# Scale factors, a norm and the shared squares reordered in the opening of an attention and expert kernel

### What is the reference?

```python
q = einsum('oc,bct->bot', Wq, layernorm(x)) + bq      # k and v from ctx
dot = einsum('bhdt,bhds->bhts', q, k) / sqrt(16)
x = x + einsum('bhts,bhds->bhdt', softmax(mask(dot)), v)
h = layernorm(x)
x = x + sigmoid(h @ shared_gate.T) * (h @ shared_up.T) @ shared_down.T + top2_of_8_experts(h)
```

### Which lines change?

- `weight_norms`: VectorE adds the two halves of the squared weights, and the column sums take 4 matmuls instead of 8. The squares of the biases move to GpSimd, ahead of the sums. The query factor loses its own chain on GpSimd; for batch 0, `balance` computes the query and the key factor in one chain over four columns.
- `balance` of batch 1: ScalarE's squares of the context stand ahead of unit 1's projections; their sum on TensorE and all behind it come after unit 1, between the first scores.
- `split_shared`: the squares come after unit 1, their sum between scores of the first group, the three float16 copies among later work, and the subtractions later in GpSimd's queue.
- `WARM` goes from (3, 1) to (2, 1).

```diff
--- before.py
+++ after.py
@@ -33,7 +33,8 @@
 NK = 55
 IT = 1 / 8
 WHOLE = 2
-WARM = (3, 1)
+HALVES = (-0.5, -0.45, -0.4)
+WARM = (2, 1)
 SPLIT = ((-0.08, 0.19), (0.01, 0.39), (0.05, 0.43), (0.24, 0.31), (0.35, 0.4))
 
 IW = (128, 128, 96)
@@ -130,6 +131,7 @@
         CH = [big[:, o:o + 2048].bitcast(HF).rearrange("p (r k t) -> p r k t", r=2, k=2) for o in (21888, 15360)]
         SQA = few[:, 0:4].rearrange("p (a k) -> p a k", a=2)
         NQK, BB, PW, IQ, KN = few[:, 4:8], few[:, 8:12], few[:, 12:16], few[:, 16:18], few[:, 18:20]
+        IK = few[:, 16:20]
         COL = few[:, 20:36].rearrange("p (a k) -> p a k", a=2)
         mhalf = sb("mhalf", [128, 4], F32)
         MX = sb("MX", [128, 2, 16], F32)
@@ -265,10 +267,10 @@
             tv = -1 - .25 * IT if w == 1 else w - 2 + 0.65 * IT
             mring += [(tv, ("v", w, 0)), (tv + (.1 if w == 1 else 1.0499999999999998) * IT, ("v", w, 1))]
         mring.append((-3 + 3.6 * IT, ("w",)))
-        mring.append((-1.26, ("z",)))
+        mring.append((-1 + 1.2 * IT, ("z",)))
         mring.append((.5537, ("wz",)))
         for b in range(B):
-            mring.append((2 * b - 3 + 3.7 * IT if b == 0 else 2 * b - 4 + 5.8 * IT, ("f", b)))
+            mring.append((2 * b - 3 + 3.7 * IT if b == 0 else -1 + .3 * IT if b == 1 else 2 * b - 4 + 5.8 * IT, ("f", b)))
         ring.sort()
         mring.sort()
         zi = {name: i for i, (_, name) in enumerate(ring)}
@@ -523,31 +525,32 @@
             act.at(-15, squares)
 
             def mm(e):
-                e.wait_ge(s["sw2"], 1)
+                e.wait_ge(s["sw2"], 2)
                 e.wait_ge(s["oo"], 1)
                 for i in range(2):
                     for o in range(2):
-                        for kt in range(2):
-                            ins = e.matmul(PS[:, bank, 2 * i + o:2 * i + o + 1], SQW[:, i, kt, 128 * o:128 * o + 128],
-                                           OO[:, 0:1], start=(kt == 0), stop=(kt == 1))
+                        ins = e.matmul(PS[:, bank, 2 * i + o:2 * i + o + 1], SQW[:, i, 0, 128 * o:128 * o + 128],
+                                       OO[:, 0:1], start=True, stop=True)
                 ins.then_inc(s["mp"], 1)
             pe.at(when_at[name], mm)
+
+            def halves(e):
+                e.wait_ge(s["sw2"], 1)
+                e.tensor_tensor(SQW[:, :, 0, :], SQW[:, :, 0, :], SQW[:, :, 1, :], ALU.add).then_inc(s["sw2"], 1)
+            dve.at(when_at[name] + DA - .001, halves)
+
+            def biases(e):
+                e.wait_ge(s["w"], 32)
+                pch.step(e, e.tensor_tensor(BB, bqkc[:, :], bqkc[:, :], ALU.mult))
+                e.tensor_scalar(BB[:, 0:2], BB[:, 0:2], 1 / 8, None, ALU.mult)
+                pch.step(e, e.tensor_scalar(BB[:, 2:4], BB[:, 2:4], 512.0, None, ALU.mult))
+            pool.at(when_at[name] - .001, biases)
 
             def fetch(e):
                 e.wait_ge(s["mp"], yi[name] + 1)
                 dch.step(e, e.tensor_copy(NQK, PS[:, bank, 0:4]))
-                e.tensor_tensor(BB, bqkc[:, :], bqkc[:, :], ALU.mult)
-                e.tensor_scalar(NQK[:, 0:2], NQK[:, 0:2], 131072.0, None, ALU.mult).then_inc(s["mc"], 1)
+                e.tensor_scalar(IQ, PS[:, bank, 0:2], 32.0, None, ALU.mult).then_inc(s["mc"], 1)
             dve.at(when_at[name] + DA, fetch)
-
-            def base_q(e):
-                e.wait_ge(s["mc"], yi[name] + 1)
-                pch.step(e, e.tensor_scalar(BB, BB, 512.0, None, ALU.mult))
-                pch.step(e, e.tensor_tensor(IQ, NQK[:, 0:2], BB[:, 0:2], ALU.add))
-                pch.step(e, e.tensor_scalar(IQ, IQ, 1e-30, None, ALU.max))
-                pch.step(e, e.tensor_tensor(IQ, IQ, PW[:, 0:2], ALU.pow))
-                pch.step(e, e.tensor_scalar(IQ, IQ, 8.0, None, ALU.mult))
-            pool.at(when_at[name] + .3 * IT, base_q)
 
         def split_weights():
             name = ("wz",)
@@ -677,7 +680,7 @@
                         ins.then_inc(s["sqa"], 1)
                 return f
             for kt in range(2):
-                act.at(-14 if b == 0 else when_at[name] - 1.2 * IT if b == 1 else 2 * b - 4 + (-0.13, 0.05)[kt], squares(kt))
+                act.at(-14 if b == 0 else -1.95 if b == 1 else 2 * b - 4 + (-0.13, 0.05)[kt], squares(kt))
 
             def mm(e):
                 take_bank(e, name)
@@ -706,9 +709,10 @@
                 if b >= WHOLE:
                     e.tensor_tensor(CS[:, b % 2:b % 2 + 1], CV[:, b % 2:b % 2 + 1], mhalf[:, 0:1], ALU.pow)\
                         .then_inc(s["cs"], 1)
-                pch.step(e, e.tensor_tensor(KN, KN, BB[:, 2:4], ALU.add))
-                pch.step(e, e.tensor_scalar(KN, KN, 1e-30, None, ALU.max))
-                pch.step(e, e.tensor_tensor(KN, KN, PW[:, 2:4], ALU.pow))
+                k, c = (KN, slice(2, 4)) if b else (IK, slice(0, 4))
+                pch.step(e, e.tensor_tensor(k, k, BB[:, c], ALU.add))
+                pch.step(e, e.tensor_scalar(k, k, 1e-30, None, ALU.max))
+                pch.step(e, e.tensor_tensor(k, k, PW[:, c], ALU.pow))
                 e.tensor_tensor(r8, KN, IQ, ALU.mult).then_inc(s["krd"], 1)
             pool.at(when_at[name] + .31 * IT, ratio)
 
@@ -759,7 +763,7 @@
                 for i, (v, o, _, _) in enumerate(cells):
                     ins = e.activation(o, v, ACT.Square, accum_out=ZS[:, i:i + 1])
                 ins.then_inc(s["zq"], 1)
-            act.at(-1.9, squares)
+            act.at(-1.0, squares)
 
             def mm(e):
                 take_bank(e, name)
@@ -780,17 +784,23 @@
                 for i, (_, _, _, size) in enumerate(cells):
                     ins = e.tensor_scalar(ZC[:, i:i + 1], ZC[:, i:i + 1], size, None, ALU.mult)
                 ins.then_inc(s["zf"], 1)
-            pool.at(when_at[name] + .4 * IT, factor)
+            pool.at(when_at[name] + .1 * IT, factor)
 
             def upper(e):
                 e.wait_ge(s["zf"], 1)
                 for i, (v, _, _, _) in enumerate(cells):
                     ins = e.activation(v, v, ACT.Identity, scale=ZC[:, i:i + 1])
                 ins.then_inc(s["zt"], 1)
-                e.wait_ge(s["zt"], 1)
-                for v, o in full:
+            act.at(-.95, upper)
+
+            def halves(m):
+                def f(e):
+                    e.wait_ge(s["zt"], 1)
+                    v, o = full[m]
                     e.activation(o, v, ACT.Copy).then_inc(s["zh"], 1)
-            act.at(-.95, upper)
+                act.at(HALVES[m], f)
+            for m in range(3):
+                halves(m)
 
             def lower(m):
                 def f(e):
@@ -799,7 +809,7 @@
                         e.wait_ge(s["nm"], 1)
                     n = sizes[m]
                     e.tensor_tensor(outs[m][:, n:2 * n], STG[m], outs[m][:, 0:n], ALU.subtract).then_inc(s["sw"], 1)
-                pool.at(-.9, f)
+                pool.at(-.4 + .001 * m, f)
             for m in range(3):
                 lower(m)
```

### Where does the old version spend its time?

The page is one execution under the profiler, slowest core; times in us unless marked ns, Lnnn a source line. Parts: engine busy times, 40 slices in busy tenths (PEclk is TensorE's granted clock), DMA queues, the critical chain, the costliest instruction groups (busy, mean ns, idle before and its releaser), DMA issues.

```text
span 653.7 us, 12535 instructions
## 1 busy us (share of the span) xinstructions
PE 607.9 (93%) x4082; PEld 259.4 (40%) x4082; DVE 507.0 (78%) x982; ACT 472.2 (72%) x662; POOL 364.0 (56%) x497
## 2 busy tenths in 40 slices
PE   4799989999999999999999999889999899999988
PEld 4544333333333333333333332224554466666533
DVE  2489899999999999999999999855437734454577
ACT  3654899899899899899898879984432266667511
POOL 5558554684684684684684463051642577777510
PEclk9899999999999999999999999999999999999999
DMA  8642335545436436444333342124797333333278
GB/s 289 210 136 73 103 112 148 145 130 150 144 98 184 141 101 186 137 149 133 109 117 119 108 127 80 36 65 121 177 222 169 81 89 105 101 103 100 89 234 305
DMA packets 64990, 88.66 MB, mean 136 GB/s; under 512 B 12624, under 2 KB 45264, under 8 KB 63904
## 3 DMA queue, kind: packets, MB, share of 16 engines
q1 hardware_dynamic: 60032, 68.72, 34.1%
q0 software_dynamic: 4896, 19.14, 12.0%
HBM read 63.75 MB, written 32.74 MB: 148 GB/s over the span
## 4 chain that ended last, share of the span: by engine, by line
PE 72%; DVE 10%; issue 7%; ACT 5%; POOL 3%; DMA 2%; SPq 1%; ACTq 0%; POOLq 0%; DVEq 0%
PE PS L1080 17%; PE PS L983 11%; PE PS L1052 8%; DVE MX L993 7%; PE PS L1764 7%; PE PS L1303 6%; PE PS L842 5%; PE PS L1575 4%; PE PS L1827 3%; ACT E L1066 2%; PE PS L837 2%; PE PS L988 1%; PE PS L930 1%; POOL E L1360 1%; PE PS L1722 1%
## 5 line engine op out<-in xcount | busy, mean ns | idle before, releaser
L993 DVE TENSOR_REDUCE MX<-PS 128x1 f32<-128x512 f32 x512 | 323.2, 684 | 17.2 <-PE PS L983 15.3
L1066 ACT ACTIVATE E<-PS 128x1024 f32<-128x1024 f32 x256 | 253.5, 1020 | 32.7 <-PE PS L1052 28.6
L983 PE MATMUL PS<-BIG 53*128 53x512 f16 x512 | 128.7, 384 | 12.2 <-DVE MX L993 10.6
L1080 PE MATMUL PS<-E,BIG 128*32 128x512 f32 x1024 | 136.4, 605 | 2.0 <-ACT E L1066 2.0
L1052 PE MATMUL PS<-BIG 55*128 55x512 f16 x512 | 101.3, 382 | 8.2 <-ACT E L1066 3.5
L876 POOL TENSOR_TENSOR ML<-BIG,ML 128x512 f32<-128x512 f32 x30 | 38.3, 1276 | 102.8 <-ACT BIG L852 102.6
L983 PEld LDWEIGHTS PS<-BIG 53*128 53x128 f16 x512 | 34.4, 93 | 134.0 <-DVE MX L993 120.1
L1786 DVE SCALAR_TENSOR_TENSOR E<-WP,PS 128x352 bf16<-128x352 f32 x39 | 20.3, 522 | 51.8 <-ACT WP L1776 51.8
L1764 PE MATMUL PS<-BIG,CT 128*128 x312 | 54.2, 318 | 0.5 <-issue 0.5
L852 ACT ACTIVATE BIG<-PS,BIG 128x256 f32<-128x256 f32 x64 | 35.7, 560 | 25.7 <-PE PS L837 14.3
L1052 PEld LDWEIGHTS PS<-BIG 55*128 55x128 f16 x512 | 26.3, 94 | 49.1 <-ACT E L1066 19.3
(11 more groups left out here) (262 smaller groups left out, 925.4 us busy)
## 6 DMA issues: line engine op xcount, KB each, us to landing
scr_parts<-WP SPq DMA_DIRECT2D x96, 128.0 KB
BIG<-scr_parts SPq DMA_DIRECT2D x64, 192.0 KB
BIG<-in_we POOLq DMA_DIRECT2D x8, 1088.0 KB, 15.0
scr_u<-ML SPq DMA_DIRECT2D x32, 256.0 KB, 2.9
X<-in_x SPq DMA_DIRECT2D x8, 512.0 KB, 6.8
CT<-in_ctx SPq DMA_DIRECT2D x8, 512.0 KB, 4.0
ML<-scr_u SPq DMA_DIRECT2D x16, 256.0 KB
ML<-scr_recs SPq DMA_DIRECT2D x16, 256.0 KB
```

The costliest lines, as they stand in the source:

```text
L983: e.matmul(PS[:, yi[name] % 3, :], QK[rows, qb(u), 0, j0 + jj, 128 * tt:128 * tt + 128], QK[rows, qb(u), 1, j0 + jj, :], start=True, stop= ...
L993: e.tensor_reduce(MX[:, g % 2, c:c + 1], PS[:, yi[name] % 3, :], AX.X, ALU.max)\
L1066: e.activation(E[:, st, 2 * jj:2 * jj + 2, :], PS[:, slot(name):slot(name) + 2, :], ACT.Exp, scale=1 / 1024).then_inc(s["rc"], 1)
L1080: ins = e.matmul(PS[32 * hh:32 * hh + 32, AVB, :], VT[:, b % 2, st, 4 * (g % 4) + hh, :], E[:, st, hh, :], start=(st == 0), stop=(st == 3))
```

### How long did it take before?

| | before |
|---|---|
| time, median of 3 runs | 660.84 us (658.09 to 663.87) |
| profiled execution, its own time | 655.75 us |
| its span | 653.7 us |
| TensorE busy | 607.9 us (93%) |
| VectorE busy | 507.0 us (78%) |
| ScalarE busy | 472.2 us (72%) |
| GpSimd busy | 364.0 us (56%) |
| TensorE busy, 0 to 60 us | 36.4 of 60 us |

### What was expected?

It took the opening stretch to be bound by a chain, not an engine. Gains of 2.2 + 1.2 less 2.0 gave 1.4 us, up to 3.4, likeliest 2.8: 658.0 us, with 653.5 to 661.5 holding it 8 times in 10.

### Did it help?

Run time went up by 1.6%.

| | before | with the change |
|---|---|---|
| time, median of 10 runs | 658.25 us (655.64 to 663.87) | 671.15 us (664.71 to 674.84) |
| ratio to before | | 1.0158, 95% interval 1.0109 to 1.0207 |
| profiled execution | 655.75 us | 672.67 us |
| span | 653.7 us | 670.7 us |
| mean granted clock of TensorE | 0.992 | 0.962 |

The kernel is slower by 1.1 to 2.1%, where 658.0 us was forecast. (In all comparisons here executions more than 1.5% above the fastest of the same kernel are left out.) One correction to the table ahead of the prediction: TensorE was busy for 46.4 of the first 60 us, not 36.4.

A forecast was written before the change was run, and what follows sets the result against it.

The forecast's parts named there:

- six or seven of them at half speed give back about 2 us: First scores: the low clock falls on six or seven of them while TensorE waits some 5 us, costing about 2 us.
- strongest way to end slower: First group: clock low through all sixteen scores, shared weights' split late, about 664 us; slower by over 1% given 0.05.
- The sum: Whole opening stretch: 2.2 + 1.2 - 2.0 = 1.4 us gained, up to 3.4 if the clock holds, likeliest 2.8.
- The scores start at 31.8 us: Start of the first scores: near 31.8 us rather than 34.03, set by the first unit's key loads, 2.2 us gained.
- The factor chain saves 1.1 us: Scale factors: GpSimd's query chain goes and the joint chain starts near 12.95 us, leaving 1.1 us.
- the halved column sums gain nothing: Before the scale factors: sums halve from 3.57 to about 1.8 us but still end near 11.9, gaining nothing.
- A product less is worth 0.12 us a step: Scores of the first group: each dummy product costs 0.12 us, so sixteen fewer give 1.9 us, 1.2 in the sum.
- The gain reaches the end: Stages after the 32 scores: they should only shift, so the opening's likeliest gain of 2.8 us carries through.

### Why was the prediction wrong?

**Main cause.** The change let TensorE finish the second unit's projections early, so that it stood idle for 8.3 us directly ahead of the first scores. Its granted clock fell to 0.50 (1.2 GHz) in that time and did not come back for the next 46 us: what followed were scores with two constant products behind each (matmuls whose result isn't used), and not a run of back-to-back matmuls. All TensorE work from the first score to the first exponential ran at about half speed, and that exponential started 15.6 us later, where the whole span grew by 17.0 us. With 72 constant products in the idle stretch the clock stayed at 1.00 and the kernel took 659.31 us, level with 658.29 before, instead of 671.15. With 40 products behind the idle stretch, ahead of the first score, the clock returned after some 4 us and the kernel took 663.85 us. An idle stretch of 5.9 us put at the same place in the kernel before, with none of the change, gave a ratio of 1.0232.

**The step that failed: "six or seven of them at half speed give back about 2 us".** The forecast saw the wait (some 5 us, measured 8.3) and that the low clock would fall on the scores. It gave no reason for the number of six or seven. At the measured 1.07 us a step that is about 7 us, which is what the low clock lasted in the kernel before (26.7 to 33.5 us), where projections ran back to back behind the idle stretch. With scores behind it the low clock lasted 46 us, over all 32 scores of the first unit. Nor was the price of one step right: it grew by 0.43 us, from 0.64 to 1.07, so seven would have cost 3 us. The first exponential started 15.6 us later; against a forecast cost of 2 us that is nearly the whole miss. The forecast also named a clock that stays low through the first group as its strongest way to end slower, but priced that at 664 us, with 0.05 for any end slower by over 1%. It stopped at sixteen scores, and gave fewer products as one of two reasons, the longer idle time as the other. The number of products is not the reason: the change with three products again took 674.62 us, its clock back after some 24 us, and the kernel before with two products a score kept its full clock.

**The sum.** The terms of the forecast add up to a gain of 1.4 us, or 3.4 if the clock holds; it took 2.8 as likeliest without a reason for leaning that way. It started from 660.84 us, the median of three executions, where ten gave 658.25. Both are small beside the miss of 13 us.

**The scores start at 31.8 us: missed.** They started at 34.27 us, no earlier than before (34.03). The forecast moved the last load, issued at 30.12 us before, by the 1.1 us by which the factors come earlier, and gave it some 2 us to land. It was issued at 30.99 us and took 3.1. The store of the key parts went out at 22.91 us, 0.37 later than before, though the parts were ready at 21.77: it stands in SyncE's queue behind the stores of the mask rows, which ended at 20.48, and behind that of the query parts. From the last piece of that store 5.8 us passed until the first load of keys could go. With the new factor chain alone the store started 0.35 us earlier than before, and the last load still went 0.18 later, so an earlier store is no earlier load here; why it lands no earlier is open. All that TensorE gained ahead of the loads, it waited.

**The factor chain saves 1.1 us: near.** Alone it brought the first evacuation from 16.95 to 16.02 us, 0.93 us; in the trace of the whole change, where the weights arrived later (their second square started at 8.61 us, before at 7.49), 0.57. That the halved column sums gain nothing held, as VectorE's addition came after its earlier work. But the forecast counted the gain as part of the end, and alone it changed nothing in seven of ten executions (ratio 0.9992, 0.9964 to 1.002), as the loads take over. The other three took 669 to 675 us at mean clocks of 0.962 to 0.974, so this part alone may lose the clock at times.

**A product less is worth 0.12 us a step: right.** At full clock the step was 0.64 us instead of 0.75, which is 0.11 us, and this edit alone in the kernel before gave a ratio of 0.9955 (0.9929 to 0.998), the only gain of the two parts that were run alone.

**The gain reaches the end: not even at full clock.** With the clock kept up by 72 products the first exponential came 1.4 us earlier and the last only 0.4. In that trace GpSimd's subtractions for the shared weights waited for ScalarE's copy until 48.43 us (47.00 before), and the third unit's split behind them came 1.45 us later. That this took the gain away is read from the chain and not tested.

### What carries over to other kernels?

Before moving dense matmul work forward, ask what the engine does between it and the next work: if the next work hangs on a load, time saved becomes idle time, and the clock can be lost for much longer than the wait. Read the granted clock beside the busy share, and price a low clock by the work that follows it, with each kind of work on its own. Where an idle stretch can't be avoided ahead of thin, mixed work, a few microseconds of back-to-back products, in the wait or right behind it, are cheap: 72 constant products in the wait delayed nothing here, and 40 behind it took 6.5 us, against a loss of 17 us in the profiled execution. Neither made this change a gain: 659.31 and 663.85 us, with 658.29 and 657.77 before. The Trainium skill, "TensorE: Matmul & The Clock Gate", section "HAM oscillation — how this bites in real kernels", describes the same trap of waits for DMA that throttle the array again; the 8.3 us wait of this kernel agrees with it, with a cost that goes on long behind the wait.

### What was not expected of the hardware?

- TensorE showed busy for 46.33 of 46.60 us and kept a granted clock of 0.50 throughout, while 40 products back to back brought it to 1.00 in some 4 us, and the projections of the kernel before in some 7 us (26.4 to 33.5 us). What in the mixed work keeps the clock low, no run shows.
- The same scores hold a full clock: with two products a score it was 1.00 from 40 to 45 us in the kernel before with only that edit, and 1.00 from 35 to 40 us with the filled wait. So from one and the same work either level can follow, by the level at its start.
- The low stretch is not of fixed length: in the profiled execution of the change it ended at about 80.7 us, and its executions had mean clocks from 0.958 to 0.977, some 57 to 30 us at half clock by the two levels. Their times follow, from 674.84 to 664.71 us, about 0.4 us for each us at half clock.
